# A recurrence in four chains of two chunks instead of three chains, with smaller pieces of side work

## What was changed

From step 1056 to step 4095 the recurrence runs in four chains of two chunks; before and behind that it keeps its three chains. In these steps z and GELU of a first-layer group are done in six pieces of 42 or 43 columns (steps 0 to 5 and 7 to 12 of the group's 13) instead of four pieces of 64, and the matmuls of a group start 13 steps ahead of its z instead of 16. The second layer's sums are evicted in twelve pieces instead of eight, in all steps. The counts that other engines wait for are changed to match.

```diff
--- before.py
+++ after.py
@@ -27,7 +27,7 @@
 
 
 CHAINS = ((0, 3), (3, 3), (6, 2))
-CHAINS_M = ((0, 3), (3, 3), (6, 2))
+CHAINS_M = ((0, 2), (2, 2), (4, 2), (6, 2))
 NW = len(CHAINS)
 NM = len(CHAINS_M)
 CHAIN_OF = [_w for _w, (_o, _n) in enumerate(CHAINS) for _ in range(_n)]
@@ -67,6 +67,7 @@
 W2N = 4
 NE = 8
 Z4 = (0, 64, 128, 192, 256)
+Z6 = (0, 43, 86, 128, 171, 214, 256)
 G = 13
 PS = 24
 CP = 30
@@ -207,7 +208,7 @@
 
 
 def f1_step(g):
-    return FS + G * g - 16
+    return FS + G * g - (13 if g >= 2 and z_cut(g - 2) is Z6 else 16)
 
 
 def p_base(h):
@@ -220,13 +221,19 @@
 
 
 
+def z_cut(g):
+
+    return Z6 if FS + G * (g + 1) < HALF else Z4
+
+
+C_Z = [0]
+for _g in range(NI * HC):
+    C_Z.append(C_Z[-1] + len(z_cut(_g)) - 1)
 ZM_AT, GL_AT = {}, {}
 for _g in range(NI * HC):
-    for _f in range(2):
-        GL_AT[FS + G * _g + 2 * _f + 7] = (_g, 2 * _f)
-        GL_AT[FS + G * _g + 2 * _f + 8] = (_g, 2 * _f + 1)
-    for _p in range(4):
-        ZM_AT[FS + G * _g + (0, 2, 3, 5)[_p]] = (_g, _p)
+    for _p in range(len(z_cut(_g)) - 1):
+        GL_AT[FS + G * _g + 7 + _p] = (_g, _p)
+        ZM_AT[FS + G * _g + (_p if z_cut(_g) is Z6 else (0, 2, 3, 5)[_p])] = (_g, _p)
 for _t in ZM_AT:
     assert DVE_FREE[_t]
     DVE_FREE[_t] = False
@@ -276,9 +283,9 @@
 Q_STEP = {}
 for _h in range(NPS):
     _s = p_base(_h) + 69
-    for _n in range(8):
+    for _n in range(12):
         EV_STEP[_h, _n] = _s = place(DVE_FREE, _s, 1)[0]
-    assert _s < p_base(_h) + 8 * G + 4, (_h, _s - p_base(_h))
+    assert _s < p_base(_h) + 8 * G + 10, (_h, _s - p_base(_h))
     for _p, _t in enumerate(place(ACT_FREE, _s + 1, 16)):
         TH_STEP[_h, _p] = _s = _t
     Q_STEP[_h] = _s + 1
@@ -906,11 +913,11 @@
                 i.then_inc(s_r, 1)
 
             def evac(h, n):
-                p = n % 4
+                s, p = divmod(n, 6)
                 f = h % 4
-                cs = slice(64 * n, 64 * (n + 1))
+                cs = slice(256 * s + Z6[p], 256 * s + Z6[p + 1])
                 i = vector.tensor_tensor(out=zb[h % 2][:, cs], in0=acc[:, cs],
-                                         in1=al2[:, 256 * f + 64 * p:256 * f + 64 * (p + 1)], op=ALU.mult)
+                                         in1=al2[:, 256 * f + Z6[p]:256 * f + Z6[p + 1]], op=ALU.mult)
                 if n == 0:
                     i._wait_ge(s_f2, HC * (h + 1))
                 i.then_inc(s_z1, 1)
@@ -988,9 +995,10 @@
 
                 if t in ZM_AT:
                     g, p = ZM_AT[t]
-                    cs = f1_ps[g % 2][:, Z4[p]:Z4[p + 1]]
+                    zcut = z_cut(g)
+                    cs = f1_ps[g % 2][:, zcut[p]:zcut[p + 1]]
                     c = g % HC
-                    i = vector.tensor_tensor(out=cs, in0=cs, in1=al1[:, c:c + 1].to_broadcast([128, 64]),
+                    i = vector.tensor_tensor(out=cs, in0=cs, in1=al1[:, c:c + 1].to_broadcast([128, zcut[p + 1] - zcut[p]]),
                                              op=ALU.mult)
                     if p == 0:
                         i._wait_ge(s_f1, g + 1)
@@ -1142,9 +1150,9 @@
                                     scalar.wait_ge(s_ss[p][f], 16 * (HC // 2))
                         elif i_ >= 2:
                             scalar.wait_ge(s_f2, 4 * HC * (i_ - 1))
-                    i = scalar.activation(out=hbuf[i_ % 2][c][:, 64 * half:64 * (half + 1)],
-                                          in_=f1_ps[g % 2][:, 64 * half:64 * (half + 1)], func=AF.Gelu)
-                    i._wait_ge(s_zm, 4 * g + 1 + half)
+                    cs = slice(z_cut(g)[half], z_cut(g)[half + 1])
+                    i = scalar.activation(out=hbuf[i_ % 2][c][:, cs], in_=f1_ps[g % 2][:, cs], func=AF.Gelu)
+                    i._wait_ge(s_zm, C_Z[g + 1])
                     i.then_inc(s_gl, 1)
                 if t in TH_AT:
                     h, p = TH_AT[t]
@@ -1153,7 +1161,7 @@
                     if p == 0:
                         i._wait_ge(s_q, h)
                     elif p == 1:
-                        i._wait_ge(s_z1, 8 * (h + 1))
+                        i._wait_ge(s_z1, 12 * (h + 1))
                     i.then_inc(s_th, 1)
 
 
@@ -1288,7 +1296,7 @@
                     g = F1_AT[t]
                     i_, c = divmod(g, HC)
                     if g >= 2:
-                        tensor.wait_ge(s_gl, 4 * (g - 1))
+                        tensor.wait_ge(s_gl, C_Z[g - 1])
                     else:
                         tensor.wait_ge(s_alv, 9)
                         if g == 0:
@@ -1311,14 +1319,14 @@
                         h, k = divmod(n, HC)
                         i_, f = divmod(h, 4)
                         if f == 0:
-                            tensor.wait_ge(s_gl, 4 * (HC * i_ + k + 1))
+                            tensor.wait_ge(s_gl, C_Z[HC * i_ + k + 1])
                         if k % 4 == 0:
                             tensor.wait_ge(s_w2[n // 4 % W2N], 16 * (n // 4 // W2N + 1))
                         if n == 0:
                             tensor.wait_ge(s_alv, 9)
                         if k == 0:
                             if h >= 1:
-                                tensor.wait_ge(s_z1, 8 * h)
+                                tensor.wait_ge(s_z1, 12 * h)
                             tensor.matmul(out=acc, lhsT=zero[:, 0:128], rhs=zero, start=True, stop=False,
                                           skip_group_check=True)
                         if k == HC - 1:
@@ -1340,8 +1348,8 @@
             j = NJ - 1
             tensor.wait_ge(s_r, 16 * j)
             tensor.wait_ge(s_bxe, c_bxe(NB - 1))
-            tensor.wait_ge(s_gl, 4 * NI * HC)
-            tensor.wait_ge(s_z1, 8 * NPS)
+            tensor.wait_ge(s_gl, C_Z[NI * HC])
+            tensor.wait_ge(s_z1, 12 * NPS)
             for f in range(2):
                 tensor.wait_ge(s_qi[2 * (j % 2) + f], 16 * (j // 2 + 1))
             tensor.wait_ge(s_xo[j % 2], 16 * (j // 2 + 1))
```

## The computation

```python
x = L0_attn_x                                   # (4, 8192, 1024)
xn = layernorm(x)
Bx = einsum('bld,ed->ble', xn, W_B) + b_B
h[t] = tanh(A * h[t-1] + Bx[t])                 # 1024 channels, one step after the other
s = einsum('lbd,ed->lbe', hs, W_C) + b_C
# the feed-forward part: weights are sign(w) times the row mean of |w|
g = silu(gelu(xn @ bw1.T + b1) @ bw2.T + b2)    # 1024 -> 4096 -> 1024
out = x + s * g
```

## Where the time went without the edit

| what | value |
|---|---|
| median of three runs | 3342.14 us (3342.14 to 3345.07) |
| profiled execution, its own time | 3339.41 us |
| its span, slowest core | 3337.5 us (cores 3324.9 to 3337.5) |
| VectorE busy | 2968.4 us, 89% of the span |
| ScalarE busy | 2915.3 us, 87% |
| TensorE matmul busy | 2218.8 us, 66% |
| GpSimd busy | 1200.3 us, 36% |
| chain that ended last | ScalarE 52%, VectorE 43%, TensorE 3% |

### Its profile

How to read it: one execution, slowest core, us unless ns; L and a number is a source line. 1 busy time by engine, 2 the same in 40 slices (tenths; PEclk the granted TensorE clock), 3 DMA queues, 4 the chain that set the end, 5 groups by cost and what they waited for, 6 DMA issues and landing times.

```text
span 3337.5 us, 91585 instructions; the slowest of 8 cores (3324.9 to 3337.5 us)
## 1 busy us (share of the span) xinstructions
PE 2218.8 (66%) x13033; PEld 1364.3 (41%) x13033; DVE 2968.4 (89%) x28867; ACT 2915.3 (87%) x29179; POOL 1200.3 (36%) x1660
## 2 busy tenths in 40 slices
PE   5576645666666666666767776777777777777652
PEld 3344423444444444444444444444444444444421
DVE  7888889889888988888889999999999999999887
ACT  7999988888888888888888888888888888888876
POOL 5655646675666566656401101110111011101110
PEclk7756655787778777877778888877787888888765
DMA  6455422444444444444435444444444544444321
GB/s 191 152 166 164 133 68 80 133 146 138 135 134 138 140 134 140 134 146 144 135 118 165 136 152 131 157 146 146 142 153 134 159 137 160 139 139 146 127 94 41
DMA packets 229213, 456.94 MB, mean 137 GB/s; under 512 B 23542, under 2 KB 56566, under 8 KB 224511
## 3 DMA queue, kind: packets, MB, share of 16 engines
q1 hardware_dynamic: 227244, 448.96, 42.7%
q0 software_dynamic: 1216, 2.11, 0.4%
q10 hardware_dynamic: 150, 0.02, 0.0%
HBM read 394.35 MB, written 58.74 MB: 136 GB/s over the span
## 4 chain that ended last, share of the span: by engine, by line
ACT 52%; DVE 43%; PE 3%; issue 2%; DMA 0%; POOL 0%; DVEq 0%; ACTq 0%; POOLq 0%
ACT pk L1097 22%; DVE pk L982 20%; ACT pk L1082 15%; DVE pk L970 11%; DVE pk L993 5%; ACT d L1129 4%; ACT thb L1152 3%; ACT h_odd L1145 3%; ACT stage L1103 3%; DVE raw L901 2%; DVE zb L912 2%; ACT raw L1145 2%; ACT stage L1145 1%; DVE hsT L893 1%; DVE xsT L880 1%
## 5 line engine op out<-in xcount | busy, mean ns | idle before, releaser
L982 DVE TENSOR_TENSOR_SCAN pk<-pk,d 128x6 f32<-128x6 f32 (+1 forms) x15456 | 1620.5, 166 | 221.1 <-ACT pk L1097 2.6
L1097 ACT ACTIVATE pk<-pk 128x3 f32<-128x3 f32 (+1 forms) x15453 | 1514.7, 157 | 251.6 <-DVE pk L982 4.7
L1299 PE MATMUL pk<-xfT,w1r 128*128 128x256 bf16 x4096 | 681.2, 322 | 808.6 <-ACT h_odd L1145 397.4
L970 DVE TENSOR_TENSOR_SCAN pk<-pk,d 128x6 f32<-128x6 f32 (+1 forms) x9120 | 957.1, 166 | 129.0 <-ACT pk L1077 0.3
L1082 ACT ACTIVATE pk<-pk 128x3 f32<-128x3 f32 (+1 forms) x9117 | 893.9, 157 | 142.9 <-DVE pk L970 0.3
L1299 PEld LDWEIGHTS pk<-xfT,w1r 128*128 128x128 bf16 x4096 | 431.6, 112 | 1009.6 <-issue 911.5
L826 POOL TENSOR_SCALAR thb<-thb 128x512 f32<-128x512 f32 x64 | 95.5, 1492 | 995.1 <-ACT thb L1152 995.1
L993 DVE TENSOR_TENSOR pk<-pk,al 128x64 f32<-128x64 f32 x2048 | 450.4, 220 | 0.0
L834 POOL TENSOR_TENSOR raw<-raw 128x512 f32<-128x512 f32 x62 | 78.3, 1262 | 764.4 <-DVE raw L901 764.4
L1265 PE MATMUL pk<-xsT,wb_sb 128*128 128x256 bf16 x1984 | 329.1, 322 | 0.0
L1332 PE MATMUL pk<-w2r,h_odd 128*128 128x256 bf16 x2048 | 304.1, 301 | 4.1 <-DMA w2r<-s_d 3.9
(11 more groups left out here) (118 smaller groups left out, 2507.3 us busy)
## 6 DMA issues: line engine op xcount, KB each, us to landing
w1r<-s_d SPq DMA_DIRECT2D x512, 256.0 KB, 2.9
w2r<-s_d SPq DMA_DIRECT2D x512, 256.0 KB, 3.2
raw<-w SPq DMA_DIRECT2D x32, 1024.0 KB, 6.6
xq<-xp SPq DMA_DIRECT2D x32, 512.0 KB, 4.5
s_d<-stage SPq DMA_DIRECT2D x64, 256.0 KB, 3.1
xq<-xm SPq DMA_DIRECT2D x32, 512.0 KB, 4.6
q_d<-qb SPq DMA_DIRECT2D x64, 256.0 KB, 3.1
raw<-xm SPq DMA_DIRECT2D x32, 512.0 KB, 4.1
```

Source lines behind the costliest of these rows:

```text
L970: i = vector.tensor_tensor_scan(out=um_ps(v, t % 8), data0=hm_ps(v, t % 8), data1=d1s[:, sl, 2 * c0:2 * (c0 + n)], initial=0.0, op0=ALU.mu ...
L982: i = vector.tensor_tensor_scan(out=u_ps(w, bk, t % 8), data0=h_in, data1=d1s[:, sl, 2 * c0:2 * (c0 + n)], initial=0.0, op0=ALU.mult, op1= ...
L1097: i = scalar.activation(out=h_out, in_=pairs(u_ps(w, bk, t % 8)), func=AF.Tanh)
L1299: i = tensor.matmul(out=f1_ps[g % 2], lhsT=w1r[g % 3][:, 128 * dc:128 * (dc + 1)], rhs=xfT[i_ % 2][:, 256 * dc:256 * (dc + 1)], start=(dc ...
```

## Timing with the edit

Change in run time: +0.72%.

The changed kernel took 3367.09 us (3365.55 to 3368.13), the kernel before 3342.14 us; the ratio is 1.0072, with a 95% interval of 1.0055 to 1.0090. It is slower by 25 us. The profiled execution has a span of 3364.0 us (cores 3353.8 to 3364.0).

What follows compares the result with a forecast made beforehand. The recurrence's scan-tanh latency sets the pace in steps 1056 to 4095, with VectorE and ScalarE room close behind; at a mean step of 0.392 us, 3040 steps save 29 us, other steps unchanged, giving 3314 us, range 3286 to 3352 us.

Steps and rivals of the forecast that it cites:

- The step that failed: Steps 1056 to 4095: more pieces mean about 70% of steps carry one on VectorE instead of half.
- The first layer's matmuls: They get 13 steps ahead of their z instead of 16, and could come late where TensorE's granted clock is low.
- The latency of a round: Steps 1056 to 4095: scan 158 ns, tanh 154 ns and unchanged 74 ns handovers make 386 ns, 16 ns less.
- The doubt about this mean: If the 170 ns scan's excess belongs to the step's first scan, latency falls under 10 ns and the gain halves.
- The room on the engines: VectorE: four scans and a 43-column piece take 0.39 us, about the latency; 0.41 us with a copy; ScalarE as close.
- The named way to end slower: Four scans and a filler do not fit the round: filled steps 0.42 us, kernel 3375 us; chance of slower 0.26.

## Looking back

### Why the prediction was wrong

**The outcome has one main cause, and it was not in the sum.** The change was forecast to save 29 us and cost 25. In steps 1056 to 4095 it lost 34.4 us in 13 stops (steps of over 0.5 us where an ordinary one takes 0.40), nearly all of them in nine stops of 2 to 6 us at the same steps on all cores, and gained 9 us in all other steps. The long stops begin with a layer-norm copy on VectorE that has its step 9 to 14 steps after the input matmuls (those that make Bx) that wait for it. It is that late because z in six pieces and the second layer's sums in twelve take nearly all VectorE steps around it, and the copies are placed last. TensorE stood for 8.5 us at the first one. TensorE's other matmuls queue behind, and then z (the scaling of the first layer's sums), which needs them, or the eviction of the input sums stops the recurrence. With nothing changed but the copies placed ahead of the evictions, the stops fell to 2.3 us in sum and the kernel ran in 3337.7 us against 3344.5 us, 0.22% faster than before instead of 0.72% slower. With the three chains put back and the rest kept, the stops stayed (33.8 us on the slowest core) and the kernel took 3380 us.

The input matmuls do not use the data of that copy. The transposes that the copy reads and their own sums share one PSUM bank, so they have to wait until the bank is read out.

The Trainium skill, "PSUM — Partial Sum Buffer", section "Engine vs sequencer instructions", says that matmuls start and complete in program order. The trace agrees: the first-layer matmuls, which wait for no layer-norm copy, started at 692.67 us, behind input matmuls that had been held since the group before them ended at 680.06 us.

**The step that failed is what more pieces do.** The forecast said that about 70% of the steps would carry a piece on VectorE instead of half. That came true (70%, from 51%), but the forecast took it as occupancy inside a step only and put the waits between the engines at nothing in its sum. The step tables also say where the next piece can go: two z pieces more in every 13 steps and four evictions more in every 104 push the rest back. The last copy of the tile whose transposes are at step 1592 had step 1611 before and has 1636 now, and the input matmuls that wait for it have 1624. Worked out from these tables, the kernel before has no copy behind its input matmuls, but three in the very same step, so there was little room. The same tables put copies up to 8 steps late with the six z pieces alone and up to 4 with the twelve evictions alone; neither was run. All this could have been seen from the diff.

**The first layer's matmuls, which the forecast said could come late where TensorE's granted clock is low,** were the right instruction with the wrong reason. In the kernel with the copies early, eight input matmuls took 1.89 us at a granted clock of 0.50, the level of 1.2 GHz, as in the stop, and nothing stopped for them there. The shorter lead alone is not the cause either: with 16 steps put back, the stops still summed to 32.3 us and the kernel took 3364.9 us in its one execution. The clock lengthens a stop once it is there: eight matmuls took 1.89 us in it, against 1.05 us at the level of 2.4 GHz elsewhere.

**The latency of a round, forecast 16 ns less, was a mis-sized term.** The forecast took the mean of 170 ns for a scan of three chunks, and so 74 ns for the two handovers. The loop that sets the period goes through the first scan of a step, and that one is longer, before and after. In steps without a piece, first scan, handover, tanh and handover are in the median 177 + 33 + 158 + 33 = 401 ns before and 173 + 33 + 157 + 32 = 395 ns after. The two handovers are 66 ns, and only about 7 ns came off: steps without a piece on VectorE went from 0.4018 to 0.3948 us. The doubt about this mean was stated in the forecast, with the gain halved; together with the next point it left a third. The ordinary steps gained 9 us, not 29. (Taken from 3342.1 us, these 29 us give 3313 us, and the forecast said 3314; that changes nothing.)

**The room on the engines was right in kind and short in size.** The forecast was 0.39 us for a step with four scans and a 43-column piece, and 0.41 us with a copy. With the copies early, z steps took 0.397 us (two stops left out) and steps with a copy 0.410 us. Against a forecast gain of 9.6 ns a step, 7 ns is much: about 12 us of the 20 us missing in the ordinary steps lie in the steps with z and evictions, about 8 us in those without a piece. This view is the chain of waits of the changed kernel (start, us, what):

```profile
684.03 0.29 DVE pk L977 x4
684.33 0.11 DVE pk L1001
684.43 0.29 DVE pk L977 x4
684.72 0.10 DVE pk L1001
```

Four scans cover 0.29 us (forecast 0.28), the piece 0.10 to 0.11, and there is no gap: VectorE's rate has replaced the loop's latency as the limit of a filled step. The steps with copies went up by 8 ns (368 of them, 3 us) and those with reciprocals by 43 ns (64 of them, 3 us). The forecast had the first in its mean and left the second out. The Trainium skill, "Vector Engine (DVE) Microarchitecture Reference", section "Measured stream behaviour on trn2", gives 1.04 ns a column and about 75 ns for each instruction once they queue up. By that, a piece of 43 columns would be 120 ns and one of 64 columns 142 ns, which are estimates. The traces have 0.10 to 0.11 and 0.13 us, a little less; the 21 columns between them make 0.02 to 0.03 us, against 0.022 by the page.

**The named way to end slower missed as a mechanism.** It said that filled steps would take 0.42 us and the kernel 3375 us. The time came close, at 3367 us, but the filled steps took 0.40 us. With 70% of the steps at 0.42 us and the rest at 0.386 us, the forecast's own terms would even give 3367 us instead of 3375; that this meets the measured time is luck. A total that fits does not show the mechanism; the stops are only seen step by step.

### What to carry to other kernels

Where a table deals out one slot per step, cutting a piece of work smaller takes slots from whatever is placed after it: print, for each consumer, how far its last producer comes ahead of it, before and after, and look for pairs that turn negative. Here the loss was not spread out but came as a few long stops at the common period of the two schedules, so read the longest waits and the longest steps before the means. And an engine with time to spare, here TensorE, can stop the engines that have none, when one late release holds up its queue with their work behind.

### What the runs showed of the hardware

The first scan of a burst takes longer than those behind it in the kernel before: 178 ns against 161 to 164 for the second with the same six elements, and 157 to 159 for the third with four. The three scans of one step, shortest, median and longest duration in ns, in the kernel before:

```profile
L970 DVE TENSOR_TENSOR_SCAN pk<-pk,d x3: 159/164/178, 1212.5 to 1212.7; 128x6 f32<-128x6 f32 x2, 128x4 f32<-128x4 f32 x1
```

Over all of steps 1056 to 4095 the medians by place in the step are 177, 161 and 157 ns before. In the changed kernel, where all four scans have four elements, they are 173, 160, 159 and 160 ns. So the excess of about 13 to 16 ns goes with the first place and not with the shape; where it comes from was not tried. The mean over a group of equal instructions therefore does not tell what a smaller one would take in the first place of the burst.

From the end of a scan to the start of the tanh that waits for it took 33 ns in the median in these loops, and 32 to 33 ns back from the tanh to the next first scan.

Four scans by themselves run every 0.07 us on VectorE (four in 0.28 to 0.29 us), and steps without a piece on VectorE took 0.394 to 0.395 us; one piece of 42 or 43 columns is enough to close the gap.
